# Macaron block with routed experts: indirect DMAs in packs of four, a changed order on GpSimd, biases split on ScalarE and VectorE, and the second product taken out by ScalarE

## What was changed

- Scatters (from unit 1) and gathers (up to unit 6) are issued in packs of four, with a wait between two packs until the earlier DMAs have landed. After each group GpSimd also waits for its last DMA.
- The gathers of units 4 and 5 come after the scatters of units 6 and 7 in GpSimd's order. The final combines of these two units come as much later.
- The routing of batch 2 and the choice of its slots come 5 and 8 ticks earlier. The subtraction on the router's weights comes after another small step.
- The split of the biases into halves leaves GpSimd: ScalarE makes the high parts, VectorE the low ones.
- The second weights lie in two tensors, high and low. The second product is three 128-column matmuls a chunk into the same 128 columns (before: one of 256 and one of 128), and ScalarE copies the result out of PSUM in the place where VectorE reduced it.

```diff
--- before.py
+++ after.py
@@ -1,3 +1,4 @@
+import itertools
 from contextlib import ExitStack
 
 import concourse.bass as bass
@@ -32,6 +33,8 @@
     LAYERS = 2
     GROUP = TB * D
     AHEAD = 2
+
+    PACK = 4
     HALF = E // 2
     assert D == P
 
@@ -59,8 +62,8 @@
     ROUTE_LEN, PICK_LEN, ATT_LEN = 12, 9, 30
 
     ARRIVE = 18
-    route0 = {0: 0, 1: 16, 2: 30, 3: 49}
-    pick = {0: 10, 1: 26, 2: 46, 3: 65}
+    route0 = {0: 0, 1: 16, 2: 25, 3: 49}
+    pick = {0: 10, 1: 26, 2: 38, 3: 65}
     fold_at = {(0, 0): 9, (0, 1): 9, (0, 2): 14, (0, 3): 14, (1, 0): 15, (1, 1): 15, (1, 2): 16, (1, 3): 23}
     up_hi_at = {(0, 0): 11, (0, 1): 12, (0, 2): 13, (0, 3): 14, (1, 0): 15, (1, 1): 16, (1, 2): 17, (1, 3): 24}
     down_hi_at = {(0, 0): 16, (0, 1): 17, (0, 2): 18, (0, 3): 19, (1, 0): 22, (1, 1): 23, (1, 2): 24, (1, 3): 25}
@@ -95,11 +98,15 @@
                    + [(att[b] + ATT[k], att[b] + ATT[e], "att_" + k, b) for b in range(BATCH) for k, e in (("turn", "xT"), ("query", "qq"))])
     assert all(p[1] < n[0] or p[2:] == ("turn", n[3]) for p, n in zip(turns, turns[1:])), turns
     in_bank_before = {n[2:]: p[2:] for p, n in zip(turns, turns[1:])}
+
+    fetch = {u: begin[u] + 2 * tiles[u] + 5 for u in range(U)}
+    for u in range(units_in[0], U - 2):
+        fetch[u] = max(fetch[u], pick[u + 2] + PICK_WIDE["scatter"] + 1)
     spread = max(pick[u] for u in range(U)) + 8
     final = {}
     for u in range(units_in[0], U):
         for n, b in enumerate(UNITS[u][1]):
-            final[b] = max(begin[u] + 2 * tiles[u] + 4 + GAP + 8 * n, spread + 2, final[b - 1] + 5 if b else 0)
+            final[b] = max(fetch[u] + GAP - 1 + 8 * n, spread + 2, final[b - 1] + 5 if b else 0)
     share0 = pick[units_in[0] - 1] + PICK_LEN
     share1 = spread
     TICKS = max(final.values()) + 8
@@ -160,7 +167,7 @@
         w2_raw = sb("w2_raw", [P, E, CH, D])
 
         w1_s = [[sb(f"w1_s{h}{c}", [P, E * P], F16) for c in range(CH)] for h in range(2)]
-        w2_s = [sb(f"w2_s{c}", [P, E * 2 * D], F16) for c in range(CH)]
+        w2_s = [[sb(f"w2_s{h}{c}", [P, E * D], F16) for c in range(CH)] for h in range(2)]
         wr = sb("wr", [P, E])
         wr_top = sb("wr_top", [P, E])
         b_r = sb("b_r", [P, E])
@@ -455,23 +462,6 @@
             pool.wait_ge(consts, 21)
             g.memset(pick2[32:33, :], W1_SCALE * W2_SCALE / 16.0).then_inc(consts, 1)
 
-            def split_biases():
-                pool.wait_ge(consts, 22)
-                pool.wait_ge(b1_in, 16)
-                g.tensor_scalar(b1_raw[:, :], b1_raw[:, :], W1_SCALE, None, ALU.mult).then_inc(b1_hi, 1)
-                pool.wait_ge(b1_hi, 1)
-                g.tensor_copy(b1_s[0][:, :], b1_raw[:, :]).then_inc(b1_hi, 1)
-                pool.wait_ge(b1_hi, 2)
-                g.tensor_tensor(b1_s[1][:, :], b1_raw[:, :], b1_s[0][:, :], ALU.subtract).then_inc(b1_lo, 1)
-                pool.wait_ge(b2_in, 32)
-                pool.wait_ge(b1_lo, 1)
-                g.tensor_scalar(b2_raw[0:33, :], b2_raw[0:33, :], 16.0, None, ALU.mult).then_inc(b2_hi, 1)
-                pool.wait_ge(b2_hi, 1)
-                g.tensor_copy(b2_s[0:33, :], b2_raw[0:33, :]).then_inc(b2_hi, 1)
-                pool.wait_ge(b2_hi, 2)
-                g.tensor_tensor(b2_s[32:33, :], b2_raw[32:33, :], b2_s[32:33, :], ALU.subtract).then_inc(b2_ok, 1)
-                pool.wait_ge(b2_ok, 1)
-
             def scatter(u):
                 l, bs = UNITS[u]
                 pool.wait_ge(r_lo, order(l, bs[-1]) + 1)
@@ -481,11 +471,13 @@
                 else:
                     for c in range(len(chunks(u - ROOMS))):
                         pool.wait_ge(x_ld[(u - ROOMS) % 3][c], 16 * ((u - ROOMS) // 3 + 1))
-                for t in range(bs[0] * TB, (bs[-1] + 1) * TB):
-                    for c in range(2):
-                        g.indirect_dma_start(x_rows[u % ROOMS], bass.IndirectOffsetOnAxis(ap=slot_i[:, l, c, t:t + 1], axis=0),
-                                             x_s[:, t, :, :].rearrange("p h d -> p (h d)"), None,
-                                             bounds_check=tiles[u] * P - 1, oob_is_err=False).then_inc(s_done[u], 16)
+                for n, (t, c) in enumerate(itertools.product(range(bs[0] * TB, (bs[-1] + 1) * TB), range(2))):
+                    if u and n and n % PACK == 0:
+                        pool.wait_ge(s_done[u], 16 * n)
+                    g.indirect_dma_start(x_rows[u % ROOMS], bass.IndirectOffsetOnAxis(ap=slot_i[:, l, c, t:t + 1], axis=0),
+                                         x_s[:, t, :, :].rearrange("p h d -> p (h d)"), None,
+                                         bounds_check=tiles[u] * P - 1, oob_is_err=False).then_inc(s_done[u], 16)
+                pool.wait_ge(s_done[u], 16 * 2 * TB * len(bs))
 
             def gather(u):
                 l, bs = UNITS[u]
@@ -495,18 +487,19 @@
                         pool.wait_ge(c_done, order(0, b) + 1)
                     else:
                         pool.wait_ge(w2_lo, 2 * CH)
-                    for t in range(TB):
-                        for c in range(2):
-                            g.indirect_dma_start(back[:, b, c, t, :], None, y_rows[u],
-                                                 bass.IndirectOffsetOnAxis(ap=slot_i[:, l, c, b * TB + t:b * TB + t + 1], axis=0)
-                                                 ).then_inc(c_got[b], 16)
-
-            split_biases()
+                    for n, (t, c) in enumerate(itertools.product(range(TB), range(2))):
+                        if u < U - 1 and n and n % PACK == 0:
+                            pool.wait_ge(c_got[b], 16 * (2 * TB * l + n))
+                        g.indirect_dma_start(back[:, b, c, t, :], None, y_rows[u],
+                                             bass.IndirectOffsetOnAxis(ap=slot_i[:, l, c, b * TB + t:b * TB + t + 1], axis=0)
+                                             ).then_inc(c_got[b], 16)
+                    pool.wait_ge(c_got[b], 16 * 2 * TB * (l + 1))
+
             for n in range(TICKS):
                 for u in pick_due(n, "scatter"):
                     scatter(u)
                 for u in range(U):
-                    if n == begin[u] + 2 * tiles[u] + 5:
+                    if n == fetch[u]:
                         gather(u)
 
         @block.scalar
@@ -516,6 +509,13 @@
             def load_up(g):
                 es = slice(g * HALF, (g + 1) * HALF)
                 s.dma_start(w1_raw[:, es, :], w1[es].rearrange("e d f -> d e f")).then_inc(w1_in[g], 16)
+
+            def biases_hi():
+                act.wait_ge(b1_in, 16)
+                s.activation(b1_s[0][:, :], b1_raw[:, :], ACT.Copy, scale=W1_SCALE).then_inc(b1_hi, 1)
+                act.wait_ge(b2_in, 32)
+                act.wait_ge(consts, 17)
+                s.activation(b2_s[0:33, :], b2_raw[0:33, :], ACT.Copy, scale=16.0).then_inc(b2_hi, 1)
 
             def weight_up_hi(g, c):
                 es = slice(g * HALF, (g + 1) * HALF)
@@ -528,7 +528,7 @@
                 if c == 0:
                     act.wait_ge(w2_in[g], 16)
                 es = slice(g * HALF, (g + 1) * HALF)
-                s.activation(w2_s[c][:, :].rearrange("p (e h d) -> p e h d", e=E, h=2)[:, es, 0, :], w2_raw[:, es, c, :],
+                s.activation(w2_s[0][c][:, :].rearrange("p (e d) -> p e d", e=E)[:, es, :], w2_raw[:, es, c, :],
                              ACT.Copy, scale=W2_SCALE).then_inc(w2_hi, 1)
 
             def route_root(l, b):
@@ -574,6 +574,13 @@
                 if q >= 3:
                     act.wait_ge(e_down, q - 2)
                 s.activation(h_s[:, q % 3, 0, :], up_ps[q % 3][:, :], ACT.Relu).then_inc(e_hi, 1)
+
+            def expert_out(u, j):
+                q = first[u] + j
+                act.wait_ge(e_down, q + 1)
+                if j == 0 and u >= 2:
+                    act.wait_ge(y_st[u - 2], 16 * stores(u - 2))
+                s.activation(y_sb[u % 2][:, j, :], down_ps[q % 2][:, 0:D], ACT.Copy).then_inc(e_y, 1)
 
             def att_norm(b, t):
                 if t == 0:
@@ -636,6 +643,8 @@
                     route_hi(l, b)
                 for l, b in route_due(n, "xT"):
                     route_xT(l, b)
+                if n == 9:
+                    biases_hi()
                 for g, c in due(n, up_hi_at, 0):
                     weight_up_hi(g, c)
                 for g, c in due(n, down_hi_at, 0):
@@ -663,6 +672,8 @@
                     shares(1)
                 if n in up_at:
                     hidden(*up_at[n])
+                if n in down_at:
+                    expert_out(*down_at[n])
 
         @block.vector
         def _(dve):
@@ -681,6 +692,14 @@
             def fold_qkv():
                 dve.wait_ge(qkv_in, 32)
                 v.tensor_tensor(wqkv[:, :], wqkv[:, :], wqkv_top[:, :], ALU.subtract).then_inc(qkv_less, 1)
+
+            def biases_lo():
+                dve.wait_ge(b1_hi, 1)
```

(37 more changed lines are left out.)

## The program it belongs to

```python
def ffn(x, W_router, b_router, W1, b1, W2, b2):       # top 2 of 8 experts, D_FF = 512
    logits = flat_x @ W_router + b_router
    top_vals, top_idx = jax.lax.top_k(logits, TOP_K)
    router_weights = softmax(sparse_logits)           # over the chosen two
    for e in range(NUM_EXPERTS):
        h = jax.nn.relu(flat_x @ W1[e] + b1[e])
        y = h @ W2[e] + b2[e]
        final_output = final_output + y * w[:, None]  # w is 0 where e is not chosen
...
def attn(x, Wqkv, bqkv, Wout, bout):
    q = q / norm(q);  k = k / norm(k)
    kv = jnp.sum(k * v, axis=-2, keepdims=True)
    return jnp.einsum('btd,de->bte', q * kv, Wout) + bout
...
x = x + 0.5 * ffn(layernorm(x), ...)
x = x + attn(layernorm(x), ...)
x = x + 0.5 * ffn(layernorm(x), ...)
```

## The kernel as it stood

| | |
|---|---|
| median of 3 runs | 421.88 us (420.2 to 423.38) |
| profiled execution | 420.35 us, span 418.6 us |
| busy: TensorE matmul | 275.2 us (66%), 2824 matmuls |
| busy: VectorE | 225.4 us (54%) |
| busy: ScalarE | 127.9 us (31%) |
| busy: GpSimd | 141.4 us (34%) |
| granted TensorE clock, mean | 0.828 |
| chain of waits | PE 36%, DVE 18%, issue 17%, ACT 8%, another core or an unknown queue 7%, DMA 3%, POOL 2% |

### Profiler output for the unedited kernel

How to read it: one execution, slowest core, us unless ns; L and a number is a source line. 1 busy time by engine, 2 the same in 40 slices (tenths; PEclk the granted TensorE clock), 3 DMA queues, 4 the chain that set the end, 5 groups by cost and what they waited for, 6 DMA issues and landing times.

```text
span 418.6 us, 8121 instructions
## 1 busy us (share of the span) xinstructions
PE 275.2 (66%) x2824; PEld 232.7 (56%) x2824; DVE 225.4 (54%) x734; ACT 127.9 (31%) x278; POOL 141.4 (34%) x160
## 2 busy tenths in 40 slices
PE   0644768666849859684975868686678823995800
PEld 0312757645738649573864667575567712984700
DVE  1598637535628335863467361982546923853802
ACT  1363412411315512523115240353125401322200
POOL 4864330337240610052510716006430373033060
PEclk9985869869778957997888886999699975996965
DMA  7963311512162215321125102512117121731221
GB/s 233 308 222 74 73 56 48 120 49 59 45 131 54 56 39 64 70 62 36 44 65 108 45 20 73 106 44 58 45 45 134 45 69 33 149 111 45 67 55 38
DMA packets 60704, 33.49 MB, mean 80 GB/s; under 512 B 35799, under 2 KB 55544, under 8 KB 60666
## 3 DMA queue, kind: packets, MB, share of 16 engines
q1 hardware_dynamic: 55514, 22.48, 23.8%
q0 software_dynamic: 4096, 8.40, 6.9%
q10 hardware_dynamic: 1056, 2.10, 1.5%
HBM read 10.00 MB, written 15.07 MB: 60 GB/s over the span
## 4 chain that ended last, share of the span: by engine, by line
PE 36%; DVE 18%; issue 17%; ACT 8%; another core or an unknown queue 7%; DMA 3%; POOL 2%; POOLq 0%; DVEq 0%; ACTq 0%
PE bank L1064 9%; DVE h_s L807 6%; PE bank L1043 5%; PE bank L1042 4%; PE bank L1041 4%; PE bank L1065 4%; ACT h_s L576 4%; DVE y_sb L815 2%; PE bank L1084 2%; ACT xn L546 2%; DVE pairs L823 2%; PE bank L1067 1%; POOL w_raw L500 1%; DVE res L834 1%
## 5 line engine op out<-in xcount | busy, mean ns | idle before, releaser
L807 DVE SCALAR_TENSOR_TENSOR h_s<-bank,h_s 128x512 f16<-128x512 f32 x120 | 82.3, 686 | 97.6 <-ACT h_s L576 53.1
L576 ACT ACTIVATE h_s<-bank 128x512 f16<-128x512 f32 x120 | 70.5, 593 | 193.9 <-remote 95.8
L1064 PE MATMUL bank<-w_s,h_s 128*128 128x256 f16 (+1 forms) x480 | 109.5, 303 | 21.7 <-DVE y_sb L815 11.7
L500 POOL DMA_INDIRECT w_raw<-y_rows,slot_i x64 | 60.8, 950 | 178.7 <-DMA y_rows<-y_sb 161.7
L1041 PE MATMUL bank<-xT,w_s 128*128 128x128 f16 x480 | 102.5, 240 | 14.2 <-issue 12.9
L1043 PE MATMUL bank<-xT,w_s 128*128 128x128 f16 x480 | 102.3, 239 | 12.9 <-issue 12.8
L1042 PE MATMUL bank<-xT,w_s 128*128 128x128 f16 x480 | 102.5, 240 | 10.6 <-issue 10.6
L1065 PE MATMUL bank<-w_s,h_s 128*128 128x128 f16 (+1 forms) x480 | 100.0, 239 | 8.3 <-issue 8.3
L486 POOL DMA_INDIRECT x_rows<-x_s,slot_i x64 | 63.7, 995 | 82.3 <-issue 82.3
L815 DVE TENSOR_REDUCE y_sb<-bank 128x128 f32<-128x256 f32 x120 | 50.2, 418 | 55.9 <-remote 33.3
L1064 PEld LDWEIGHTS bank<-w_s,h_s 128*128 128x128 f16 x480 | 52.5, 109 | 36.8 <-issue 25.3
(11 more groups left out here) (119 smaller groups left out, 274.0 us busy)
## 6 DMA issues: line engine op xcount, KB each, us to landing
y_rows<-y_sb SPq DMA_DIRECT2D x56, 128.0 KB
w_raw<-in_L_ffn_W ACTq DMA_DIRECT2D x2, 1024.0 KB, 8.1
x_rows<-nought SPq DMA_DIRECT2D x2, 960.0 KB, 10.4
res<-in_L_attn_x SPq DMA_DIRECT2D x4, 256.0 KB, 3.8
x_rows<-x_s,slot_i POOLq DMA_INDIRECT x64
w_raw<-y_rows,slot_i POOLq DMA_INDIRECT x64
out<-res SPq DMA_DIRECT2D x4, 256.0 KB, 2.2
y_rows<-y_sb SPq DMA_DIRECT2D x8, 64.0 KB
```

The source lines that it names most:

```text
L500: g.indirect_dma_start(back[:, b, c, t, :], None, y_rows[u], bass.IndirectOffsetOnAxis(ap=slot_i[:, l, c, b * TB + t:b * TB + t + 1], axis ...
L576: s.activation(h_s[:, q % 3, 0, :], up_ps[q % 3][:, :], ACT.Relu).then_inc(e_hi, 1)
L807: v.scalar_tensor_tensor(out=h_s[:, q % 3, 1, :], in0=up_ps[q % 3][:, :], scalar=0.0, in1=h_s[:, q % 3, 0, :], op0=ALU.max, op1=ALU.subtra ...
L1064: mm(o[:, 0:2 * D], h_s[:, q % 3, 0, c * P:(c + 1) * P], w, start=(c == 0), stop=False, skip_group_check=True)
```

## Measured

New time over old: 0.9044, so faster.

The kernel after takes 386.4 us (median of 10 runs, 377.84 to 389.85) against 421.21 us before (10 runs). The ratio is 0.9044, 95% interval 0.8992 to 0.9096: faster. The executions of the kernel after scatter more than those of before, and the ratio compares the least disturbed of each (granted clock 0.876 to 0.888 there, 0.855 to 0.870 in the others); the two medians alone would give 0.917.

A forecast was written before the change was run, and what follows sets the result against it. The prediction took TensorE to bound ordinary stretches, with late holes while many indirect DMAs are open. From 421.9 us it took 24 for the packs and added 5 for additional matmuls: 403 us, range 385 to 422.

The forecast's parts named there:

- late holes: TensorE and ScalarE, late in a group of eight indirect DMAs: engines run out of issued instructions; packs of four cut this.
- a wait of 3.61 us of ScalarE: ScalarE, once the group's fourth indirect DMA is under way: read as the engine running out of issued instructions.
- the size of the loss: Groups of indirect DMAs: about 3 us lost per group of eight, about 13 us in the sixteen in a row.
- 49 us open to the change: Fourteen changed groups: twelve alone at 3 us, plus 13 us for the two in the sixteen.
- the prediction's 1.9 us a tile: Ordinary stretch between groups of indirect DMAs: TensorE-bound, 21 matmuls a tile, 245 matmuls in 22.0 us.
- The share that the packs win: Groups of indirect DMAs: packs of four return half of the 49 us, 24 us.
- 480 additional matmuls: Second product on TensorE, 25 matmuls a tile for 21, same columns streamed: 5 us against the change.
- the engine of the drain: Second product's result: reduction leaves VectorE, 0.418 us a tile, for ScalarE, which has room; no term in the sum.
- The biases: Split of the biases on GpSimd: counted as nothing, because its work ended before the first scatter.
- The order on GpSimd: GpSimd's indirect DMAs: the new order lets each late scatter go ahead of a gather; no separate size.
- The strongest way to slower: DMA stretches, about 145 us: packs do not help instruction supply, 16% fewer tiles, 437 us; chance of slower 0.16.

## Looking back

### Why the direction was right and the size was half of what came

**The main cause is the packs of four.** The prediction said that engines run out of issued instructions late in a row of eight indirect DMAs, and that a wait after the fourth prevents it. With only those waits added, the kernel before went from 416.56 to 380.15 us (ratio 0.91), as far as with the whole change (0.9044 and 0.9133 in two batches). With only the wait between the packs taken from the kernel after, it took 425.09 us, 2% more than the kernel before. So the waits carry the whole of the gain. They act where the prediction said: of the 56 us that TensorE waits charged to issue in the kernel before, 54 lie in groups of indirect DMAs. With packs of four 20 us are left, with packs of two 6 us, when a wait ahead of the first tile is set aside.

**What the late holes are stays open, and the prediction's reading of them fits TensorE alone.** It took a wait of 3.61 us of ScalarE, which ended at 291.90 us, for the same lack of instructions. But ScalarE stood at an instruction that waits for a semaphore, and TensorE's row for the last matmul of the product that it waited for is an old one:

```profile
287.54 0.22 PE L1043 MATMUL bank<-xT,w_s 128*128 128x128 f16 x1
...
288.92 0.22 PE L1043 MATMUL bank<-xT,w_s 128*128 128x128 f16 x1
...
291.90 0.60 ACT L576 ACTIVATE h_s<-bank 128x512 f16<-128x512 f32 x1 [3.61 <-remote]
```

ScalarE began on these two products at 291.90 and 296.35 us, 4.1 and 7.2 us after their matmuls' recorded ends, and within 0.03 us of the semaphore's updates at 291.88 and 296.33 us. Over the whole trace (products and ScalarE's rows paired in order) ScalarE starts 0.04 us after the product in the median outside the groups, and 3.05 us inside; with the packs alone it is 0.83 us inside, with packs of two 0.27 us. It was idle and more than 1 us late for 23 of 39 products inside the groups and for none of 81 outside. So two things are late in a long row of indirect DMAs: TensorE's instructions and the signals of its finished products. The ends of matmuls are modelled in the profile, so part of the second may be matmuls that ran later than their rows say. No run separates the two, and packs lessen both.

The clock has a part as well. The same 2824 matmuls kept TensorE busy 275.2 us at a mean granted clock of 0.828 before, and 255.6 us at 0.874 with the packs alone. How much of the 36 us comes by the clock was not separated.

**The step that failed is the size of the loss.** The prediction divided the 77 matmuls of one window of 10 us by the 21 of a tile, found a loss of 3 us a group, and with 13 us for one stretch of sixteen DMAs had 49 us open to the change. The window missed the last 2.2 us of its group, in which one more matmul passed:

```profile
284.72:296.66 11.94, 6.13 (x78) 4.77 (x75) 3.84 (x14) 3.87 (x14) 7.61 (x8) 0.94 0.21 55
```

Of the matmuls that start in the 10 us, 69 are of tiles; the others are of routing and attention. With 69 tile matmuls in 11.94 us this group loses 5.7 us at the prediction's 1.9 us a tile. All fourteen groups pass 832 tile matmuls, 39.6 tiles, in 166.8 us, a loss of 92 us at the same 1.9 us. Counted by VectorE's low-half rows, only 29 tiles pass in them, 5.75 us each, where a tile outside takes 2.02 us, and the loss is 166.8 - 29 x 2.02 = 108 us. By either count it is about twice the 49.

With the packs alone 72 tiles pass in 192.7 us by VectorE's rows, which at the same 2.02 us leaves 47 us. The packs win 61 us of loss inside the groups. Some 17 us are given back outside, where 48 tiles now take 2.37 us each, and 36 us reach the end by the medians (42 us between the two profiled executions, which are of different chips). The share that the packs win, put at half, was 61 of 108 us inside the groups, and 36 to 42 of 108 us at the end; the loss itself was put at half its size. With it the forecast of 403 us, 19 us less than before, missed the 386.4 us, 35 us less by the medians and 40 us less by the ratio of 0.9044.

**The second product.** The prediction put 5 us against the change for 480 additional matmuls, and nothing for the engine of the drain. The sign of the first was right: with the old second product back, the kernel after became 4 to 10 us faster (372.65 us, 0.8952 of before, against 0.9044 and 0.9133 for the kernel after). The second held: with the copy on VectorE and the 25 matmuls a tile kept, the kernel stayed where it was (386.58 us beside 386.63 us). The columns streamed are the same in both forms, and in a tile that nothing disturbs so is the time: 0.66 us from the first matmul's start to the last's with nine matmuls and 0.67 us with thirteen. The 120 second products together take 89 us with nine and 111 to 118 us with thirteen, so the cost arises where TensorE has holes or a low clock. TensorE's waits for issue are 25 us with the old form and 29 to 32 us with the new one, the wait ahead of the first tile again set aside. The kernel after issues 9341 instructions, the one with the old product 8240. That it is their number which costs is argued and was not run.

**The biases.** The prediction said that the split of the biases on GpSimd is worth nothing because it ended before the first scatter. The reason was wrong: two small VectorE operations of about 0.18 us took 1.40 and 1.85 us, each until an operation of GpSimd on the biases ended, so the slots that the first scatter needs came late. With the biases moved alone, the first scatter came 3.8 us earlier, at 22.16 us. The forecast of nothing holds within the resolution: 0.9964, interval 0.9913 to 1.0016. The Trainium skill, SBUF — State Buffer, "SBUF: two separate sides", says that VectorE and GpSimd share one pair of ports under an exclusive lock, which concerns a VectorE operation with two SBUF inputs when GpSimd's reads SBUF; the trace agrees for these two, which read two tensors in SBUF and ended within 0.05 us of GpSimd's. It does not agree for all: while another operation of GpSimd on the biases ran from 17.55 to 20.34 us, VectorE's same operation on two SBUF tensors took 0.19 us at 19.13 us.

**The order on GpSimd.** The prediction said that the changed order lets late scatters go ahead of gathers. With packs alone, TensorE waited 9.4 us once for sorted rows; in two profiled executions of the kernel after its longest such waits are 0.9 and 1.3 us. Biases, order, earlier routing and the additional wait of TensorE together are the step from 380.15 us with the packs alone to 372.65 us with everything but the new second product. The order was not run by itself, so its share of these 7.5 us (6 us by the ratios) stays open.

**The strongest way to slower** that the prediction named was an instruction supply that the packs do not help, with the same matmuls but fewer tiles, and 437 us. Without the packs something of this kind comes, in a smaller size: with packs of eight, tiles of 25 matmuls and everything else changed, the kernel took 425.09 us. The packs do help, so this did not come in the kernel after.

The sum, in medians: 416.6 us before, -36.4 for the packs, -7.5 for biases, order and ticks, all on one chip, and +4 to +10 for the second product's form make 377 to 383 us there, 0.904 to 0.919 of before. The last term is the difference between the two kernels that differ in it, so the sum places the time and does not test it.

### What to carry to other kernels

When engines show holes of about 1 us inside work that waits for no data, look at what GpSimd does then: eight indirect DMAs issued in a row let this kernel's VectorE start on a tile every 5.75 us where it takes 2.02 us otherwise, and a wait for landing after every four returned 36 of 417 us. Choose the pack by what waits behind the DMAs: two in a pack removed nearly all holes and were some 13 us slower than four, with TensorE waiting longer for sorted rows. Measure such a loss over whole groups, by units of work in the stretch against the same units outside, and not by all instructions of one engine in a part of one group. Where an engine waits, look up when the work that it waits for ended by its own row.

### What the runs showed of the hardware that was not expected

- The stall starts late, after the fourth DMA of a row or so, and then comes in steps: of the 73 holes charged to issue that lie in groups of the kernel before, 68 begin more than 4.0 us after the group's first DMA, and TensorE gets a few matmuls at a time. In one group of the kernel before the pieces came about 1.4 us apart, in one of the kernel after with packs of eight 0.7 us apart. The starts after three of the holes in the former (timeline, TensorE; another one stands at 291.88 us):

```profile
290.46 0.23 PE L1065 MATMUL bank<-w_s,h_s 128*128 128x128 f16 x1 [0.88 <-issue]
...
293.32 0.22 PE L1043 MATMUL bank<-xT,w_s 128*128 128x128 f16 x1 [1.00 <-issue]
...
295.48 0.27 PE L1043 MATMUL bank<-xT,w_s 128*128 128x128 f16 x1 [1.20 <-issue]
```

- The 16 DMA engines are not full then. The DMA share in two slow groups with packs of eight is 0.14 and 0.18. The page of the kernel before has two queues of the kind "instruction", with 0.41 and 0.11 MB over the span, so instructions come by DMA too. But none of their transfers ran between 285.4 and 298.5 us of the kernel before, while TensorE stopped and went on again several times. The queues that moved anything from 285.5 to 298 us are these two:

```profile
q0 software_dynamic: 256, 0.52, 16.6%
q1 hardware_dynamic: 272, 0.13, 3.5%
```

With packs of eight it is the same from 246.4 to 257.7 us. So what these holes wait for is not the landing of one of these transfers, and which part of the path holds the instructions stays open.

- A signal can reach the engine that waits for it long after the matmul's row has ended: 7.2 us for one product in the kernel before, 0.04 us in the median outside the groups of indirect DMAs.

- A short VectorE operation can take ten times its length beside one of GpSimd: 1.85 us for 0.17 us.
